# Two graph layers on one core: clearing transfers in quarters, 66-wide z rows, the moments' constant per edge, ee on GpSimd

**Profiler page.** One profiled execution on the slowest core, in us unless ns is written; L12 is line 12 of the kernel. 1 busy time (PEld: TensorE's weight loads), 2 busy tenths in 40 slices (PEclk: granted clock), 3 DMA queues, 4 the chain that ended last, 5 costly groups with the idle time before them and its releaser, 6 DMA issues.

```text
span 4372.8 us, 59009 instructions
## 1 busy us (share of the span) xinstructions
PE 2328.2 (53%) x12234; PEld 1894.1 (43%) x12235; DVE 2996.3 (69%) x9228; ACT 2104.8 (48%) x8934; POOL 3021.7 (69%) x3168
## 2 busy tenths in 40 slices
PE   3436666657777887879987333333333333333332
PEld 1125445545665675768877232222222222222222
DVE  6726655566667777878765777767777677777776
ACT  1648777777777777742032333333333333333332
POOL 2767777777777777777203777777777777777774
PEclk7556555555555556655578555555555555555555
DMA  9263333334443444445315222222222221112212
GB/s 291 52 190 77 82 79 86 82 78 95 95 95 83 101 101 96 106 99 110 75 20 41 36 37 36 36 35 36 36 35 36 35 35 35 36 36 35 36 35 81
DMA packets 727228, 308.45 MB, mean 71 GB/s; under 512 B 660868, under 2 KB 660996, under 8 KB 726793
## 3 DMA queue, kind: packets, MB, share of 16 engines
q1 hardware_dynamic: 610093, 156.83, 18.8%
q0 software_dynamic: 100352, 105.37, 10.8%
q10 hardware_dynamic: 16476, 43.13, 3.0%
HBM read 202.21 MB, written 102.65 MB: 70 GB/s over the span
## 4 chain that ended last, share of the span: by engine, by line
POOL 47%; issue 19%; PE 12%; DVE 8%; DMA 6%; ACT 5%; ACTq 2%; DVEq 1%; SPq 1%; POOLq 0%
POOL zg L596 28%; POOL sorted_dram L569 19%; PE half_banks L907 7%; DMA z_sb<-sorted_dram 4%; ACT half_banks L767 1%; DVE work L1232 1%; ACT z_sb L645 1%; DMA sorted_dram<-ea_sb,idx 1%; PE half_banks L1054 1%; ACTq L613 1%; ACT ohp L661 1%; ACT ohj L663 1%; DVE half_banks L1562 1%; DVE work L1592 1%; DVE half_banks L1559 1%
## 5 line engine op out<-in xcount | busy, mean ns | idle before, releaser
L569 POOL DMA_INDIRECT sorted_dram<-ea_sb,idx x1568 | 1523.7, 972 | 563.4 <-issue 466.1
L596 POOL DMA_INDIRECT zg<-z_dram,idx x1568 | 1489.2, 950 | 607.3 <-issue 606.1
L907 PE MATMUL half_banks<-z_sb,zg 128*128 128x65 f32 x4536 | 1013.1, 403 | 433.4 <-DVE work L1232 403.8
L907 PEld LDWEIGHTS half_banks<-z_sb,zg 128*128 128x128 f32 x4536 | 961.4, 313 | 604.7 <-DVE zg L1245 595.1
L767 ACT ACTIVATE half_banks<-half_banks,f_s 128x80 f32<-128x80 f32 x1568 | 358.6, 316 | 776.6 <-DVE half_banks L1562 776.6
L1065 PE MATMUL low_banks<-ident,f_top 128*80 128x128 f32 x196 | 85.2, 435 | 1063.8 <-DVE f_top L1595 1063.8
L645 ACT ACTIVATE z_sb<-z_sb 128x98 f32<-128x98 f32 x1568 | 420.3, 270 | 462.8 <-DVE z_sb L1169 402.5
L1232 DVE TENSOR_TENSOR work<-work,half_banks 128x65 f32 x2268 | 490.7, 216 | 141.6 <-PE half_banks L907 65.2
L661 ACT ACTIVATE ohp<-trow,zg 128x128 bf16<-128x128 f32 x1568 | 476.7, 386 | 163.9 <-PE half_banks L885 155.6
L1065 PEld LDWEIGHTS low_banks<-ident,f_top 128*80 128x80 f32 x196 | 27.9, 142 | 1101.8 <-DVE f_top L1595 1101.8
L1245 DVE TENSOR_TENSOR zg<-half_banks,away 128x256 f32<-128x256 f32 x1134 | 472.7, 418 | 2.0 <-issue 1.0
(11 more groups left out here) (277 smaller groups left out, 3289.1 us busy)
## 6 DMA issues: line engine op xcount, KB each, us to landing
z_sb<-sorted_dram SPq DMA_DIRECT2D x567, 132.0 KB
ea_sb<-in_edge_attr_dram SPq DMA_DIRECT2D x195, 256.0 KB
sorted_dram<-ea_sb,idx POOLq DMA_INDIRECT x1568
zg<-z_dram,idx POOLq DMA_INDIRECT x1568, 2.4
sorted_dram<-big_b ACTq DMA_DIRECT2D x4, 3465.0 KB, 32.2
sorted_dram<-big_b ACTq DMA_DIRECT2D x4, 3333.0 KB, 30.8
f_t<-t_dram SPq DMA_DIRECT2D x196, 40.0 KB, 2.9
sorted_dram<-big_b ACTq DMA_DIRECT2D x4, 1881.0 KB, 22.7
```

What stands on the lines that cost most here:

```text
L569: g_.indirect_dma_start(out=sorted_dram[BUF[c]][:, :], out_offset=bass.IndirectOffsetOnAxis(ap=idx[:, m % 4, g:g + 1], axis=0), in_=ea_sb[ ...
L596: g_.indirect_dma_start(out=zg[:, s, g, 0:ZW], out_offset=None, in_=z_dram[:, :], in_offset=bass.IndirectOffsetOnAxis(ap=idx[:, s, g:g + 1 ...
L907: ins = t_.matmul(banks[4 + n % 2][:, u * AW:(u + 1) * AW], oh_step[:, n % 2, u, :], es_sb[:, n % 4, u, 0:AW], start=True, stop=True)
```

**Starting point.**

| | us |
|---|---|
| median of 3 runs (4370.50 to 4374.32) | 4373.44 |
| the profiled execution, its own time | 4374.66 |
| its span, first to last instruction | 4372.8 |
| POOL busy | 3021.7 (69%) |
| DVE busy | 2996.3 (69%) |
| PE busy | 2328.2 (53%) |
| ACT busy | 2104.8 (48%) |
| span of POOL's 1568 scatters | 61.2 to 2106.5 |
| span of POOL's 1568 gathers | 2354.9 to 4321.6 |

**Reference program.**

```python
h = relu(layernorm(x)); aggr = segment_sum(edge_attr_64, src, 12500)
x = x + (relu(concat(h, aggr) @ W1 + b1) @ W2 + b2)
h = relu(layernorm(x)); z = h @ W_fc.T; ex = edge_attr_2 @ W_edge.T
# a: one score per edge
a = z[src] @ blk[0] + z[dst] @ blk[3] + ex @ w_e + (moments of z[src], z[dst] over all edges) @ ...
att = leaky_relu(a); w = softmax of att over the edges of one destination
x = x + segment_sum(w * (z[src] + ex @ W_e2n.T), dst)
```

**Patch.**

- `zero_fill` takes the quarters that it is to issue. Buffer 1's quarters go out before the `rank_out` of steps 2, 5, 8 and 11, buffer 2's before steps 20, 25, 30 and 35 (`FILLS`). Buffer 0 is cleared as before.
- The nine floor DMAs of the table move from ACT's start to every second step from 46 to 62 (`floor_fill`), and ACT runs one small `Copy` early, before the loop.
- `z_dram` has 66 columns. POOL sets column 65 of `z_sb` to 1.0 when the dense layers have ended (`s_one`, for which SP waits); `z_out` copies 65 columns to `z_sb` and column 65 to `t_sb`, two copies where one was. The gather brings the 1.0 with it; POOL's seven memsets of `zg` and its wait for `s_add` are gone.
- The moments' constant `c_sb` isn't added to `t_sb` but to each edge's `f_s`. `t_dram` is stored right after `z_dram` (no wait for `s_t`).
- PE writes the means to `banks[1]`, and DVE reads them from PSUM in `differences` (no copy to `sums`).
- `ee_sb` is formed by POOL, with three operations and a memset, after its two all-reduces; DVE's three instructions are gone.

```diff
+FILLS = {m: (b, (k,)) for b, first, gap in ((1, 2, 3), (2, A0[1] + 4, 5)) for k in range(4) for m in (first + k * gap,)}
-        z_dram = nc.dram_tensor("z_dram", (NPAD, ZW), F32, kind="Internal").ap()
+        z_dram = nc.dram_tensor("z_dram", (NPAD, D + 2), F32, kind="Internal").ap()
             sp.wait_ge(s_tst, 144)
+            sp.wait_ge(s_one, 1)
             for c in range(NB // CZ):
                 sp.wait_ge(s_z, c + 1)
                 sp.dma_start(z_dram.rearrange("(p b) c -> p b c", p=P)[:, c * CZ:(c + 1) * CZ, :],
-                             z_sb[:, c * CZ:(c + 1) * CZ, 0:ZW]).then_inc(s_zst, 16)
-            sp.wait_ge(s_t, 1)
+                             z_sb[:, c * CZ:(c + 1) * CZ, :]).then_inc(s_zst, 16)
...
-            pool.wait_ge(s_add, GRP * G0[NCH])
-            for s in range(SL):
-                chain(g_.memset(zg[:, s, :, ZW:ZW + 1], 1.0))
+            pool.wait_ge(s_e2, 16 * (NM // 2 + 1))
+            pool.wait_ge(s_col, NM)
+            pool.wait_ge(s_dp, NM)
+            pool.wait_ge(s_prep_sb, 1)
+            ee_2 = zg_flat[:, NT:2 * NT]
+            chain(g_.tensor_scalar(ee_2, e2_sb[:, :, 1], q_sb[:, 1:2], None, ALU.mult))
+            chain(g_.tensor_scalar(ee_sb[:, :], e2_sb[:, :, 0], q_sb[:, 0:1], None, ALU.mult))
+            chain(g_.tensor_tensor(ee_sb[:, :], ee_sb[:, :], ee_2, ALU.add))
+            chain(g_.memset(ee_sb[0:DUP, (NM - 1) * G:NT], OFF))
+            pool.wait_ge(s_o, NC)
+            g_.memset(z_sb[:, :, ZW:ZW + 1], 1.0).then_inc(s_one, 1)
             pool.wait_ge(s_zst, 16 * (NB // CZ))
...
-                            out=zg[:, s, g, 0:ZW], out_offset=None, in_=z_dram[:, :],
+                            out=zg[:, s, g, 0:ZW + 1], out_offset=None, in_=z_dram[:, :],
...
-            act.wait_ge(s_tabi, 1)
-            view = tab_dram.rearrange("(p r) c -> p (r c)", p=P)
-            for h in range(9):
+            def floor_fill(h):
+                view = tab_dram.rearrange("(p r) c -> p (r c)", p=P)
...
             act.wait_ge(s_const, 1)
+            a_.activation(f_e[:, 0:1], ones_f[:, 0:1], ACT.Copy)
             act.wait_ge(s_split, 1)
             for m in range(NM):
-                if m == 1:
-                    zero_fill(1)
-                if m == A0[1] + 4:
-                    zero_fill(2)
+                if m in FILLS:
+                    zero_fill(*FILLS[m])
...
+                if m == A0[2]:
+                    act.wait_ge(s_tabi, 1)
+                if m % 2 == 0 and 0 <= m - A0[2] < 18:
+                    floor_fill((m - A0[2]) // 2)
...
-            dve.wait_ge(s_idx, NM)
-            dve.wait_ge(s_col, NM)
-            dve.wait_ge(s_e2, 16 * (NM // 2 + 1))
-            ch(v_.tensor_scalar(ee_sb[:, :], e2_sb[:, :, 0], q_sb[:, 0:1], None, ALU.mult))
-            ch(v_.scalar_tensor_tensor(out=ee_sb[:, :], in0=e2_sb[:, :, 1], scalar=q_sb[:, 1:2], in1=ee_sb[:, :],
-                                       op0=ALU.mult, op1=ALU.add))
-            ch(v_.memset(ee_sb[0:DUP, (NM - 1) * G:NT], OFF))
...
-                    ins = v_.tensor_copy(z_sb[:, at:at + n, :],
-                                         banks[2 + k][:, 0:n * (D + 2)].rearrange("p (b f) -> p b f", b=n))
+                    zs = banks[2 + k][:, 0:n * (D + 2)].rearrange("p (b f) -> p b f", b=n)
+                    v_.tensor_copy(z_sb[:, at:at + n, 0:ZW], zs[:, :, 0:ZW])
+                    ins = v_.tensor_copy(t_sb[:, at:at + n], zs[:, :, D + 1])
...
-            ch(v_.tensor_copy(sums.rearrange("p a d -> p (a d)"), banks[5][:, 0:2 * D]))
+            sums = banks[1][:, 0:2 * D].rearrange("p (a d) -> p a d", a=2)
...
-            v_.tensor_scalar(t_sb[:, :], z_sb[:, :, D + 1], c_sb[:, 0:1], None, ALU.add).then_inc(s_t, 1)
...
-                v_.tensor_tensor(f_s[:, q % 2, :], zg[:, q % SL, :, D], ee_sb[:, bass.ds(col, G)], ALU.add)
+                v_.scalar_tensor_tensor(out=f_s[:, q % 2, :], in0=zg[:, q % SL, :, D], scalar=c_sb[:, 0:1],
+                                        in1=ee_sb[:, bass.ds(col, G)], op0=ALU.add, op1=ALU.add)
```

More of the change, by code:

```diff
@@ L191, in gnn_kernel @@
         tmp_m2 = sb("tmp_m2", [P, NM])
-        sums = sb("sums", [P, 2, D])
         mom = sb("mom", [P, 4, D])
@@ L314, in gnn_kernel @@
         s_root = sem("s_root")
-        s_t = sem("s_t")
         s_tst = sem("s_tst")
@@ L366, in gnn_kernel @@
         s_res = sem("s_res")
+        s_one = sem("s_one")
         s_out = sem("s_out")
@@ L605, in _, with zero_fill @@
             load_rows(act, dst, 1, s_dst)
-            def zero_fill(b):
+            def zero_fill(b, quarters):
                 view = sorted_dram[b].rearrange("(p r) c -> p (r c)", p=P)
@@ L611, in zero_fill @@
                 n = min(k for k in range(1, w + 1) if w % k == 0 and w // k <= G * P)
-                for k in range(4):
+                for k in quarters:
                     act.dma_start(view[:, k * w:(k + 1) * w].rearrange("p (r c) -> p r c", r=n),
@@ L617, in _ @@
             act.wait_ge(s_zrow, 1)
-            zero_fill(0)
+            zero_fill(0, range(4))
             with nc.allow_non_contiguous_dma(reason="small transposed weights"):
@@ L1043, in _ @@
             for a in range(2):
-                ins = t_.matmul(banks[5][:, a * D:(a + 1) * D], ident[0:2, a:a + 1].to_broadcast([2, P]),
+                ins = t_.matmul(banks[1][:, a * D:(a + 1) * D], ident[0:2, a:a + 1].to_broadcast([2, P]),
                                 mabs[0:2, 0, :], start=True, stop=True)
@@ L1653, in _ @@
                         dve.wait_ge(s_zg[s], it * (16 * G) + 16 * G)
-                        cm(v_.tensor_tensor(s_sb[:, :], zg[:, s, :, D], ee_sb[:, bass.ds(col, G)], ALU.add))
+                        cm(v_.scalar_tensor_tensor(out=s_sb[:, :], in0=zg[:, s, :, D], scalar=c_sb[:, 0:1],
+                                                   in1=ee_sb[:, bass.ds(col, G)], op0=ALU.add, op1=ALU.add))
                         cm(v_.tensor_scalar(zg[:, s, :, ZW + 1:RW], e2_sb[:, bass.ds(col, G), :], 0.0, None, ALU.add))
```

**Forecast.** POOL's two trains of indirect DMAs, 90% of the span, bound the kernel; only waits and starts could shrink. Terms 36.8 - 0.3 + 13.9 = 50.4 us off 4374.66, which stood 1.2 over the median, gave 4323 us, range 4314 to 4346.

**Outcome.** Run time went down by 1.2%.

| | before | changed |
|---|---|---|
| median (range, runs) | 4373.88 us (4370.50 to 4375.29, 4) | 4321.90 us (4320.88 to 4322.82, 4) |
| profiled execution, own time | 4374.66 | 4321.65 |
| its span | 4372.8 | 4319.8 |

The ratio is 0.9882, 95% interval 0.9865 to 0.9899: 52 us less. The forecast was 4323.

The account below looks back on a forecast made before the run.

Parts of the forecast that it names:

- Start: Before the first scatter: with floors and table load moved, ACT begins at 55.4 instead of 57.7, gaining 2.3 us.
- Buffer 1: Stage A, step 1: spaced clearing quarters no longer hold ACT, so POOL's 16.73 us idle time goes; gain 15.9 us.
- buffer 2: Stage A, second clearing: ACT's hold and DVE's wait for a queued group load go; gain 18.6 us.
- The bound of 2 us for each quarter: Stage A: upper bound on the stall from each of eight spaced quarters, 16 us in all; the forecast took none.
- ee: Stage A's tail: moving ee to POOL saves DVE 3.1 us but holds it 3.4 at L1239; net +0.3 us.
- 8 us for the three operations: Stage A's tail: assumed total time of POOL's three ee operations of 1568 columns, taken nearer to the cast row.
- z and t: Switch to stage C: whole z rows land sooner and t is early, so POOL's eighth step starts earlier; gain 13.9 us.
- The contention: Stage C's first gathers: four slowed beside `cubes` at 2.5 us each, 10 us against 9.3 before; cost 0.7 us.
- The wider row: Rival, 9%: 66-float rows make each of 1568 gathers 0.0149 us dearer, +23 us, 4346.
- POOL shuts DVE out for long: Rival, 13%: all three POOL ee operations take 7.0 us, holding DVE 16.4 instead of 3.4 us; 4336.
- The quarters don't free: Rival, 12%: transfers, not ACT's issue, delay group loads, so the second buffer's clearing costs what it did; 4342.
- Slower: Rival, 4%: each of eight quarters stops POOL for its whole 11.2 us drain, 89.6 us of stalls; 4413.

Follow-up runs that it names:

- the burst: Changed kernel with buffer 1's four clearing DMAs again all before step 1 and buffer 2's all before step 20: 4361.15 us, ratio 0.9964.

**Why the prediction was right, step by step.**

- **What bounds.** Right: the trains' means didn't move, and every gain stands where POOL waits less or starts earlier.
- **Start, -2.3 against -7.6.** The step was right for what it priced, and it lacked a term. ACT became free before DVE's product, as written. But the product itself came 5.4 us earlier, because POOL's constants did. My start timeline began at 47 us: the 12.28 us ahead of the affine_select stood in the trace of before, and I took the time of the first product as given. Had I followed it back, I could have named the idle time; that a GpSimd add elsewhere removes it no row of before could tell.
- **Buffer 1, buffer 2, -34.5 against -36.9.** Right in mechanism and size: counted from the first scatter, before is 16.9 us behind at the 168th scatter (forecast 15.9) and 18.6 more at the 224th (forecast 18.6); the burst gives 32.0 of it back. Right too was that buffer 2's wait isn't ACT's hold alone. Zero for the spaced quarters' own transfers held as well: POOL's longest idle time between the first scatter and 2018 us is 1.31 us, though DVE waits 10.31, 11.87 and 9.40 us for group loads beside three of the quarters, as the forecast of up to 11 us had it. The bound of 2 us for each quarter wasn't needed, and 4.9 us when the quarters follow more closely says how near it was.
- **ee, +0.3 against +3.6 (tail and switch).** The mechanism was right, one engine waits for the other's whole operation; the size of the term "8 us for the three operations" was off. They took 12.10 us (4.31, 4.30, 3.49), 2.7 ns per column of a tensor_scalar, where I had taken a cast as the nearest row. DVE lost 7.1 us at three `away`, not 3.4. With 12.10 us in place of 8 the step's own formula gives 7.5; it was the duration. (The first `away` came 1.85 us into the first operation, not 0.9, and the holds by the tensor_scalars ended 0.9 us ahead of their ends.) The estimate of 3.4 us for the add, from the Trainium skill, GPSIMD Engine Reference, "Performance versus the Vector engine", stood beside the sum; the trace has 3.49, and I should have weighed it against the cast.
- **z and t, -13.9 against -13.6.** The release of the eighth step, counted from the last z copy, was 99.3 us before and is 85.7 now. Two sizes inside it were off and partly cancel: the last store landed 2.7 us behind the last z copy and the first gather came 3.8 behind it, where I had 4.5 + 0.3; and step 0's sums ended 84.8 us behind that copy, where I had 84.4. So POOL was at the eighth step ahead of the sums and waited 2.02 us, where the forecast had the sums 1 us ahead of POOL. The contention was 9.9 us against 10. The parts don't add up, as each is needed: 13.2 us of it hang on the whole rows, 11.9 on the early t, and 7.1 on the mean in PSUM, by one run each.
- **The rivals.** The wider row is refuted (950 ns at either width). POOL shuts DVE out for long: half true, 7.1 us, between my value and the rival's 16.4. The quarters don't free: refuted at this spacing, but its premise holds for buffer 2, where in the burst the transfers and not ACT's issue set the wait. Slower: no quarter stopped POOL.
- **The sum.** 50.4 against 53.0 us of span. It is nearer than its terms, and that is luck: the start gave 5.3 us more than forecast, ee 3.3 less, the scatters 2.4 more, the rest 1.9 less. Without the unforeseen start the forecast would have been 2.7 us too low in its time instead of 2.6 too high.

**What to carry to other kernels.**

Where one queue carries large transfers, issue them one at a time, several steps of the issuing engine apart. A burst costs twice: it holds the engine that issues (13.0 us at buffer 1), and the loads of others queue in its transfers (19.0 us at buffer 2, where the engine that issued was long free again). Before a long operation goes to an idle GpSimd, price it from a row of its own kind and cut it into pieces shorter than the wait that DVE has anyway; and keep one operand of DVE's long tensor_tensor in PSUM while GpSimd issues DMAs. Follow the first late instruction back to time zero, even where the change seems not to touch it.

**What the hardware showed that I hadn't expected.**

- A GpSimd tensor_tensor anywhere in the program, even one of 16 columns at 2077 us, moved POOL's first affine_select from 12.8 to 14.3 us down to 2.5 us: twelve traces with it, two without.
- Four clearing DMAs at once delayed a group load by which DVE stood for 23.00 us; spaced by some 55 us they cost DVE up to 11.87 us and POOL nothing.
- A store of 260 out of every 264 bytes took 15.8 to 16.6 us to land and one of all 264 took 2.5; the gathers didn't care.
- A GpSimd tensor_scalar of 1568 columns with a stride of two took 4.31 us and a tensor_tensor with both inputs dense 3.49.
- Scatters of 957 or 960 ns and gathers of 944 or 947; whether by the program is open, and so is the cause.
